# The first kept pair of a binary convolution block's second pass: computed by GpSimd alone

**Trace summary.** How to read it: one execution, slowest core, us unless ns; L and a number is a source line. 1 busy time by engine, 2 the same in 40 slices (tenths; PEclk the granted TensorE clock), 3 DMA queues, 4 the chain that set the end, 5 groups by cost and what they waited for, 6 DMA issues and landing times.

```text
span 207.7 us, 8218 instructions
## 1 busy us (share of the span) xinstructions
PE 167.5 (81%) x3770; PEld 123.6 (60%) x3770; DVE 176.6 (85%) x314; ACT 161.3 (78%) x118; POOL 47.1 (23%) x42
## 2 busy tenths in 40 slices
PE   0598899969869999999999987968777579858710
PEld 0345686648648999766666655756656358556610
DVE  3699689999768799998998999899999997887950
ACT  2697899978759999999656279989997698968330
POOL 1005775564912300000000001326206001320000
PEclk9999999999999999999999999999999999999975
DMA  6999999999999700000000008999999999999795
GB/s 201 436 384 424 416 324 394 389 366 366 348 354 366 273 3 3 5 3 3 3 3 3 3 6 358 300 390 419 430 415 431 425 410 433 428 419 393 321 407 233
DMA packets 7442, 58.61 MB, mean 282 GB/s; under 512 B 1265, under 2 KB 1265, under 8 KB 4209
## 3 DMA queue, kind: packets, MB, share of 16 engines
q1 hardware_dynamic: 6176, 51.53, 61.9%
q0 software_dynamic: 1152, 6.42, 8.2%
q10 hardware_dynamic: 80, 0.15, 0.3%
HBM read 32.41 MB, written 25.69 MB: 280 GB/s over the span
## 4 chain that ended last, share of the span: by engine, by line
PE 39%; DVE 25%; ACT 13%; DMA 10%; issue 8%; POOL 1%; SPq 1%; DVEq 0%
PE ps L775 39%; DVE x_all L733 6%; DMA out_dram<-x_all 6%; ACT ps L489 5%; DMA x_all<-in_x_dram 4%; ACT signs L363 4%; DVE x_all L712 3%; DVE stats_stage L616 2%; DVE stats_stage L615 2%; DVE sums L515 2%; DVE swapped L533 2%; DVE swapped L532 2%; DVE stats_stage L609 2%; ACT y_kept L461 2%; DVE sums L511 1%
## 5 line engine op out<-in xcount | busy, mean ns | idle before, releaser
L775 PE MATMUL ps<-signs,w_taps 64*64 64x392 bf16 x2592 | 162.1, 328 | 20.2 <-DVE x_all L733 15.1
L775 PEld LDWEIGHTS ps<-signs,w_taps 64*64 64x64 bf16 x2592 | 114.4, 106 | 57.9 <-issue 27.0
L775 PE MATMUL ps<-swapped,w_taps 64*64 64x392 bf16 x1152 | 101.7, 328 | 3.0 <-issue 3.0
L363 ACT ACTIVATE signs<-x_all,neg_total 128x3136 bf16<-128x3136 f32 (+4 forms) x36 | 75.6, 2107 | 13.9 <-PE ps L775 10.7
L775 PEld LDWEIGHTS ps<-swapped,w_taps 64*64 64x64 bf16 x1152 | 65.8, 106 | 7.0 <-issue 2.5
L489 ACT ACTIVATE ps<-ps,shift,scale 128x1568 f32<-128x1568 f32 (+1 forms) x21 | 32.7, 1562 | 13.8 <-PE ps L775 12.5
L733 DVE TENSOR_TENSOR x_all<-x_all,ps 128x1568 f32<-128x1568 f32 (+1 forms) x21 | 35.8, 1710 | 3.6 <-ACT ps L489 3.1
L615 DVE BATCH_NORM_STATS2 stats_stage<-ps 128x6 f32<-128x392 f32 x40 | 22.7, 567 | 6.3 <-PE ps L775 5.7
L609 DVE BATCH_NORM_STATS2 stats_stage<-y_kept 128x6 f32<-128x448 f16 x42 | 23.4, 615 | 1.9 <-ACT y_kept L395 1.8
L616 DVE BATCH_NORM_STATS2 stats_stage<-ps 128x6 f32<-128x392 f32 x40 | 22.3, 556 | 0.0
L387 ACT ACTIVATE x_all<-x_all 128x1456 f32<-128x1456 f32 (+2 forms) x15 | 22.2, 1482 | 0.0
(11 more groups left out here) (64 smaller groups left out, 70.6 us busy)
## 6 DMA issues: line engine op xcount, KB each, us to landing
x_all<-in_x_dram SPq DMA_DIRECT2D x15, 1568.0 KB, 8.7
out_dram<-x_all SPq DMA_DIRECT2D x10, 1568.0 KB, 10.8
out_dram<-x_all SPq DMA_DIRECT2D x12, 784.0 KB, 6.8
x_all<-in_x_dram POOLq DMA_DIRECT2D x8, 784.0 KB, 12.9
x_all<-in_x_dram SPq DMA_DIRECT2D x2, 784.0 KB, 5.3
y_kept<-in_L_conv_w_dram ACTq DMA_DIRECT2D x1, 144.0 KB, 2.8
y_kept<-in_L_conv_w_dram SPq DMA_DIRECT2D x1, 144.0 KB, 3.3
params<-in_L_conv_b_dram SPq DMA_DIRECT2D x2, 0.2 KB, 5.7
```

What stands on the lines that cost most here:

```text
L363: return nc.scalar.activation(signs[:, j, first + 1:end + 1, 1:W + 1], x_pair[:, first * W:end * W].rearrange("p (h w) -> p h w", w=W), AC ...
L775: return nc.tensor.matmul(ps[col:col + C, bank, 0:CHUNK], w_taps[row:row + C, tap, :], rows, start=(tap == 0), stop=(tap == TAPS * TAPS - 1))
```

**Starting point.**

- median of three runs (lowest, highest): 210.06 us (208.65, 210.49)
- profiled execution: time, span: 209.51 us, 207.7 us
- DVE, TensorE, ACT, GpSimd busy: 176.6, 167.5, 161.3, 47.1 us
- bytes moved, mean rate: 58.61 MB, 282 GB/s
- chain that ended last: TensorE, DVE, ACT, DMA: 39%, 25%, 13%, 10% of the span

**Reference program.**

```python
def block(x, w, b, gamma, beta):
    v = group_norm(x, groups=32)                       # two channels to a group
    wc = clip(w - mean(w, axis=1), -1, 1)
    y = conv3x3(sign(v), sign(wc) * mean(abs(wc), axis=(1, 2, 3))) + b
    y = (y - mean(y)) * rsqrt(var(y) + 1e-5)           # over all images and pixels, by channel
    return x + relu(y * gamma + beta)
```

**Modification.** GpSimd computes the first kept pair (number 0) alone, in four parts of 784 pixels, each as a scaling, a maximum with zero and an addition to x, one after the other, through one buffer. ACT and DVE do nothing for this pair. SyncE's stores of its halves wait for GpSimd's parts 2 and 4. GpSimd does this before it scales the second kept pair (number 1), with one reload issued in between and the others behind. Cut to its core:

```diff
--- before
+++ after
-    FIRST_ENDS = (0, 2 * CHUNK, 3 * CHUNK, HALF, HALF + 2 * CHUNK, PIX)
-    FIRST_PARTS, PARTS = len(FIRST_ENDS) - 1, 2
-    FIRST_HALF = FIRST_ENDS.index(HALF)
+    FIRST_PARTS, PARTS = 4, 2
...
         def parts_before(n):
-            return FIRST_PARTS + PARTS * (n - 1) if n else 0
+            return PARTS * (n - 1)
...
@@ SyncE, store_kept @@
-                sp.wait_ge(added_kept, parts_before(n + 1) if half else FIRST_HALF if n == 0 else parts_before(n) + 1)
+                if n == 0:
+                    sp.wait_ge(first_added, FIRST_PARTS // 2 * (half + 1))
+                else:
+                    sp.wait_ge(added_kept, parts_before(n) + half + 1)
...
@@ GpSimd, scale_kept @@
-                    pool.wait_ge(added_kept, FIRST_PARTS)
+                    pool.wait_ge(first_added, FIRST_PARTS)
...
@@ GpSimd @@
+            def do_first(part):
+                if part:
+                    pool.wait_ge(first_added, part)
+                some = slice(part * 2 * CHUNK, (part + 1) * 2 * CHUNK)
+                scaled = stats_stage[:, 0:2 * CHUNK]
+                nc.gpsimd.tensor_scalar(scaled, y_kept[:, kept_index(0), some], scale[:], shift[:],
+                                        ALU.mult, ALU.add).then_inc(first_step, 1)
+                pool.wait_ge(first_step, 2 * part + 1)
+                nc.gpsimd.tensor_scalar(scaled, scaled, 0.0, None, ALU.max).then_inc(first_step, 1)
+                pool.wait_ge(first_step, 2 * part + 2)
+                nc.gpsimd.tensor_tensor(kept_x(0)[:, some], kept_x(0)[:, some], scaled,
+                                        ALU.add).then_inc(first_added, 1)
+
             pool.wait_ge(affine_ready, 1)
+            do_first(0)
+            do_first(1)
             load_again(2, 0)
+            do_first(2)
+            do_first(3)
+            load_again(2, 1)
             load_again(3, 0)
-            load_again(2, 1)
             scale_kept(1, 0)
             scale_kept(1, 1)
             load_again(3, 1)
...
@@ ACT, half_of_kept @@
-                if n == 0:
-                    for part in range(FIRST_HALF) if half == 0 else range(FIRST_HALF, FIRST_PARTS):
-                        if part in (2, 4):
-                            act.wait_ge(kept_relu, part - 1 if part == 2 else part)
-                        elif part == 3:
-                            act.wait_ge(added_kept, 1)
-                        relu_kept(0, FIRST_ENDS[part], FIRST_ENDS[part + 1], first_stage(part))
-                    return
-                if n % 2:
+                if n == 0 or n % 2:
                     return
...
@@ DVE, half_of_kept @@
                 if n == 0:
-                    for part in range(FIRST_HALF) if half == 0 else range(FIRST_HALF, FIRST_PARTS):
-                        add_kept(part, kept_x(0)[:, FIRST_ENDS[part]:FIRST_ENDS[part + 1]], first_stage(part))
                     return
```

More of the change, by code:

```diff
@@ L182, in binary_conv_block @@
         added_kept = sem("added_kept")
+        first_step = sem("first_step")
+        first_added = sem("first_added")
         place_stored = [[sem(f"place_stored_{n}_{half}") for half in range(2)] for n in range(KEEPS - 2)]
@@ L214, in quarters @@
             return 4 * k + 2 * g + r + 1
[L216 to L224, removed]
         def read_outs(t, g):
@@ L726, in half_of_kept @@
                     else:
-                        add_kept(FIRST_PARTS + PARTS * (n // 2 - 1) + part, some, stage[:, slot, :])
+                        add_kept(PARTS * (n // 2 - 1) + part, some, stage[:, slot, :])
             def add_step(t, g):
```

**Forecast.** GpSimd's chain was taken to bound: from 120.8 us, four parts of 16.4 us, DMA issues and a scaling put DVE's second kept pair at about 141.2, not 139.30; 210.06 + 2.1 = 212.2 us, range 209.3 to 215.2.

**Effect.** The edit cost 5.0% of the run time.

| | before | after |
|---|---|---|
| median | 209.36 us (four runs, 208.37 to 210.49) | 219.2 us (four runs, 216.54 to 220.22) |
| profiled execution: time, span | 209.51 us, 207.7 us | 219.21 us, 217.4 us |
| shift ready; from there to the end | 120.8 us; 86.9 us | 119.5 us; 97.9 us |
| DVE, TensorE, ACT, GpSimd busy | 176.6, 167.5, 161.3, 47.1 us | 175.7, 174.4, 157.8, 67.5 us |

The kernel is slower: the ratio is 1.0501, with a 95% interval of 1.0427 to 1.0575. The prediction was 212.2 us, slower, with a range of 209.3 to 215.2. The second pass begins when the shift is ready, and from there to the end the profiled execution lost 11.0 us; its first pass happened to be 1.3 us shorter.

What follows compares the result with a forecast made beforehand.

Steps and rivals of the forecast that it cites:

- the 4 us taken off DVE: Second pass: the first kept pair's adds, about 3.9 us, leave DVE, some 4 us ahead by the third step's first addition.
- a wait for GpSimd: DVE's second kept pair can't begin before about 141.2 us; the 4 us gained become a wait of nearly 6 us.
- little would be won back behind it: DVE is over 90% busy until 175 us, so little of the 2 us lateness is won back.
- Its case for a gain: GpSimd's additions and maxima a quarter faster: it ends near 133.5 us, DVE keeps some 2 us, time about 208.3 us.
- the maximum, put at 1.0 us like the scaling: GpSimd's maximum per 784-element part, estimated as the scaling's 1.0 us, within about 4.1 us a part, 16.4 for four.
- A term that the sum left at zero: SyncE's in-order queue: step stores queue behind the first pair's late halves, DMA engines start later; no time given.
- The rival on TensorE's clock: Theory from the experiments: TensorE's lowered clock after its idle 9.7 us costs the other 4 us; no chance given.

**Why the prediction was right in its direction and wrong in its size.**

**The main cause.** The kernel went from 209.36 to 219.2 us mostly because GpSimd's maxima with zero take 2.2 to 2.4 us for 784 elements. With them GpSimd needs 22.6 us for the first kept pair, and the second kept pair, which it scales next, comes to DVE 7.0 us later than before the change. With the four maxima left out, and nothing else changed, the kernel took 211.42 us, a ratio of 1.0106 to before instead of 1.0501.

**What held.** The prediction said that the 4 us taken off DVE would meet a wait for GpSimd, that this wait lies on the path by way of the second kept pair's store and the reload behind it, and that the time would be slower. DVE did wait, 8.48 us, and the chain of waits runs through all four maxima, that store and that reload. It also said that little would be won back behind it: from the landing of that store to the end it took 50.5 us, before 50.4. Its case for a gain had a slip that the outcome doesn't hang on: additions and maxima a quarter shorter would have ended the pair at about 134.3 us by its own numbers, not 133.5, which leaves about 1 us of gain and not 2.

**The step that failed: the maximum, put at 1.0 us like the scaling.** The prediction reckoned scaling, maximum and addition for each of four parts, and had no row for the maximum. To put it at the scaling's 1.0 us took the cost of one operation of an instruction for that of another with the same name. The scaling took 0.99 us as a multiplication and an addition in one instruction; the maximum took 8.95 us in four parts where 4.0 had been reckoned. The rest of that term came out close: scaling 4.4 us (4.0 reckoned), additions 7.4 (7.7). The addition of the second kept pair began 25.5 us behind the shift where the prediction had it at 20.4, a difference of 5.1 us, and the maxima's excess is 4.95. Variants of the instruction show what the length hangs on, though not why: multiplication followed by addition took 0.84 to 0.99 us whether its two values were constants or came from SBUF; a lone maximum or a lone multiplication took 2.2, a maximum with an addition or a multiplication with a maximum 2.8 to 3.0, with a source of 16 or 32 bits alike. The Trainium skill, "GPSIMD Engine Reference", section 4.1 on engine selection, has operations of one input run at roughly line rate on GpSimd. The trace agrees for multiplication followed by addition, 0.84 us for 784 elements where DVE's addition of as many took 0.98, and differs for every other form tried, 2.2 us or more; the measurement decides.

**A term that the sum left at zero: a store that takes longer.** The prediction saw that SyncE's queue would hold step stores behind GpSimd's halves, and gave it no time. SyncE waited 16.1 us for these halves, the DMA engines moved 55 GB/s in a stretch in which they had moved 352, and up to the landing of the second kept pair's store they were idle 11.8 us instead of 4.4. That store then took 15.76 us instead of 11.81: 4.0 us more. The DMA engines were no slower in that time, 426 GB/s and 423 before; they moved 6.71 MB instead of 5.00, of which 0.9 MB more by GpSimd's reloads and 0.8 MB more by SyncE's queue. Moving the two stores of GpSimd's pair behind the next step's stores took the ratio from 1.0501 to 1.0382, and in a second pair of kernels, in which the maximum took its zero from SBUF, from 1.0559 to 1.0392, both times with intervals that overlap; the landing came 1.4 to 1.7 us earlier behind the shift, the end of the profiled executions only 0.3 to 0.7. With the maxima left out the second kept pair was 1.5 us early, the DMA engines were idle only 5.1 us up to the landing, and the store still took 15.98 us, with 6.73 MB moved meanwhile. So the long store comes with the change even where the maxima are left out. Whether the order of the stores or the later place of GpSimd's reloads, which the change moved behind its parts, fills the DMA engines there stays open: the reloads were not tested by themselves.

**The gain on DVE was smaller than reckoned.** The prediction had DVE 4 us ahead by the third step's first addition. It began 15.2 us behind the shift, before 16.8: 1.6 ahead. DVE's copies beside GpSimd's work took up to 1.42 us instead of 0.40, 2.75 us more in all by then. The Trainium skill, "SBUF — State Buffer", section "SBUF: two separate sides", says that GpSimd and some DVE instructions take one port pair as an exclusive lock for a whole instruction, and the loser blocks; these lengthened copies agree. It cost nothing in this kernel, as DVE then waited 8.48 us.

**The rival on TensorE's clock.** After 9.7 us of idleness the granted clock was 0.54, and a half step took 6.1 us instead of 3.2. With TensorE kept busy in the wait, by multiplications into PSUM columns that nobody reads, that half step took 4.9 us and the clock was 0.74. The median did not fall, 219.58 us, a ratio of 1.0543 with an interval of 1.0403 to 1.0683, but the profiled execution took 96.4 us from the shift to the end instead of 97.9. Whether the clock costs a part of the last 4 us is not decided. But the first 7.0 us were lost before it fell, and without the maxima the store took just as long, 15.98 us, with the clock at 1.00 until it landed, so that the long store does not need it.

**What to carry to other kernels.**

A duration read from a row holds for the operations that the row's instruction has, not for its name: look for a row with the same operations, and without one give the term a range as wide as the rows of its kind. Work moved to an idle engine is late for everything behind it in that engine's program and for every queue that waits for it in order; reckon both, the next task of the engine and the transfers that stand behind the wait. A single wait need not be the whole price: here 7 us of lateness came with a store that took 4 us longer.

**What the runs showed of the hardware.**

- GpSimd's tensor-scalar instruction on 128 x 784 elements: multiplication followed by addition 0.84 to 1.0 us, in some rows 1.3; a lone maximum or multiplication 2.2; maximum and addition, or multiplication and maximum, 2.8 to 3.0 us. The first in the second pass took 1.44 us instead of 0.99 for the scaling, 2.40 instead of 2.19 for the maximum.
- DVE's copies of 64 x 928 elements between SBUF tiles took 0.40 us alone and up to 1.42 us beside GpSimd's instructions; its additions with an operand in PSUM stayed at 1.79 us.
- TensorE's granted clock was 1.00 up to the wait of 9.7 us and 0.54 in the 6.5 us in which TensorE ran behind it; with multiplications in the wait it was 0.74 in the 6.5 us behind.
- The time to landing of the second kept pair's store (0.8 MB) grew with all that the DMA engines, fully busy, moved meanwhile, and not with their rate, 421 to 426 GB/s: 11.81 us with 5.00 MB, 14.03 with 5.97, 15.76 with 6.71, 15.98 with 6.73.
